# A two-layer graph network on one core: side jobs placed in other slots, two buffers for the transposed input, other PSUM banks in the last two turns

## The chip, the core and the metric

The kernel runs on one core of a Trainium2 chip. The metric is the device time of one execution in microseconds (us); the median of several runs is compared. TensorE is called PE here, VectorE DVE, ScalarE ACT, GpSimd POOL and SyncE SP, as in the profile.

## What is computed

16 graphs of 512 nodes with 128 features go through two attention layers, each followed by a residual sum and a layer norm.

```python
def layer0(x, adj, ...):                       # 4 heads of 32
    adj = where(row of adj is empty, 1e-6, adj)
    support = (x @ weight) split into heads
    f1, f2 = support . weight_u, support . weight_v
    w = leaky_relu(f1 + f2, 0.2)               # 512 x 512 for each head
    masked = w @ adj                           # 512 x 512 x 512 for each head
    attn = softmax(where(masked != 0, masked, -inf))
    return tanh(attn @ support + bias + x @ proj_w.T + proj_b)

def layer1(x, mask, ...):                      # dense attention
    q, k, v = relu(x @ W* + b*)
    h = clip(q @ k.T * mask, 0, 9e13) - 9e15 * (1 - mask)
    return softmax(h) @ v

x = layernorm(x + layer0(x, adj))
x = layernorm(x + layer1(x, adj))
```

## The kernel before

Every engine's instruction stream is written out by hand; no scheduler moves anything. A loop over **turns** g = -1 to 17 (`turns`, class `Turn`) pipelines three graphs: turn g masks the head tiles of graph g, finishes layer 0 of graph g-1 and starts its layer 1, finishes layer 1 of graph g-2, and prepares graph g+1. A turn has 20 **slots** s. Slots 0 to 3 hold the four tiles of dense scores (128 rows by 512) of graph g-2, slots 4 to 19 the 16 tiles of head scores (4 heads of 4 row blocks). Turn 1 has no dense tiles and turn 16 no head tiles.

In a slot, PE (L457 to L482) computes the scores of tile s (`head_scores`: eight products, four with `w_hi` and four with `w_lo`, the two halves of a float split into two rounded parts), transposes the tile of three slots before (`flip_tile`) and then, if the table names one for this slot, does a **side job**. DVE masks the tile and finds its maximum, ACT takes the exponential (`exp_tile`) and copies the transposed tile out of PSUM (`copy_flipped`). Tiles rotate over four `score` banks and two `flip` banks.

The side jobs stand in the tables of L72 to L77. `f2` and `f1` make the logit terms of graph g+1, `sp0` and `sp1` its supports and skip terms, from the transposed input `xT_sb`; `o0` to `o3` are the four products of the dense probabilities with v; `x1t` transposes the result of layer 0, and `q`, `k`, `v` are its projections. `first_sp0` and `first_sp1` are the supports of graph 0, made in turn 0. All of them use one PSUM bank, `side`, and go by two counters: `s_side` counts jobs done by PE, `s_side_read` jobs read, so a job waits until the one before it has been read. A support is read by ACT first (`side_out`, L502, which stands behind the slot's exponential in ACT's order) and then by DVE (`bias_skip`, L738); the `o` jobs are read by DVE (`dense_out`, L757).

`head_values` (L406, slot 3) multiplies the four transposed head probabilities with the supports into the bank `headsT`, and `heads_job` (L415, slot 5) transposes the result back. DVE and ACT work on it in place (scale, skip, tanh, residual L713, statistics) until `centre_x1` (L718, slot 9). POOL makes `w_lo` (L848, two instructions for each head, behind DVE's rounding `w_hi`, L646), `cap`, `adj_r` and the inverse standard deviations. SP issues the loads in this order in a turn: xT of g+1 (L320, which waits until the last support job of the graph before has been done, since there is one `xT_sb`), the adjacency of g+1 (L338), the store of f2 and its four broadcast loads (L342, L349), x, the output.

Of the kernel before, what the change touches and what calls it, by code (L numbers as in the profile page):

```python
# [30 lines left out]
P = 128  # L31
# [10 lines left out]
HEADS = 5  # L42

# [13 lines left out]
STATS2 = {5: ("o0", (0,)), 6: ("o1", (1,)), 7: ("o3", (2, 3))}  # L57
WRITE_OUT = 16
# [18 lines left out]
SECOND_JOBS = {4: "first_sp0", 5: "first_sp1", 7: "f2", 9: "sp0", 10: "sp1", 11: "f1"}  # L77


class Turn:  # L80


    def __init__(self, g, before):
# [4 lines left out]
        self.dense = 2 <= g <= GRAPHS + 1  # L88
        self.next = g < GRAPHS - 1
# [3 lines left out]
        if self.dense:  # L93
            jobs.update(DENSE_JOBS)
        if self.prev:
            jobs.update(PREV_JOBS)
# [15 lines left out]
    def due_now(self, s, lag):  # L112


        return [s - lag] if self.has_tile(s - lag) else []
# [31 lines left out]
def build(nc, x, xT, adj, w0, u0, v0, bias0, projT, proj_b, wvT, bv, wkT, bk, wqT, bq, out):  # L147
    with ExitStack() as ctx:  # L148
# [28 lines left out]
        xT_sb = sb("xT_sb", [P, N])  # L177
# [64 lines left out]
        s_xT = sem("xT_loaded")  # L242
# [51 lines left out]

        def loads(graph, parity):

            return (graph - parity) * 8 + (16 if parity else 0)
# [8 lines left out]
        def _(sp):  # L306
            def load(dst, src):
                sp.dma_start(dst, src).then_inc(s_weights, 16)

            sp.dma_start(wp[:, 0:P], w0).then_inc(s_uv, 16)  # L310
            sp.dma_start(uv_row[:, 1, :], v0.broadcast_to([P, P])).then_inc(s_uv, 16)

            for t in turns():
                g, q = t.g, 1 - t.p
                if t.next:

                    if t.heads:
                        sp.wait_ge(s_side, (t.side["first_sp1"] if g == 0 else t.before.side["sp1"]) + 1)
                        sp.nop(nofuse=True)
                    sp.dma_start(xT_sb[:], xT[bass.ds(g + 1, 1)].rearrange("o f n -> (o f) n")).then_inc(s_xT, 16)  # L320
# [30 lines left out]

                if t.heads:
# [11 lines left out]
        def _(pe):  # L364
# [15 lines left out]
            def dense_scores(t, s, i):  # L380
                pe.wait_ge(s_side_read, t.before.side["k"] + 1)
# [36 lines left out]
            def side_job(t, name):  # L418
                if name in ("f2", "sp0", "sp1"):
                    pe.wait_ge(s_xT, (t.g + 2) * 16)  # L420
# [7 lines left out]
                if due(t.side[name]):  # L428
                    pe.wait_ge(s_side_read, t.side[name])
                if name == "f2":  # L430
                    for b in range(NB):
                        mm = nc.tensor.matmul(side[b * D:(b + 1) * D, 0:P], w_f[:], xT_sb[:, b * P:(b + 1) * P],
                                              start=True, stop=True, tile_position=(0, b * D))
                elif name in ("sp0", "sp1", "first_sp0", "first_sp1"):
                    for b in range(2):
                        at = (2 * int(name[-1]) + b) * P
                        mm = nc.tensor.matmul(side[:, b * 2 * P:(b + 1) * 2 * P], xT_sb[:, at:at + P], wp[:],  # L437
# [6 lines left out]
                elif name in ("q", "k"):  # L444
                    mm = nc.tensor.matmul(side[:], (wq_sb if name == "q" else wk_sb)[:], x1T[:], start=True, stop=True)  # L445
                elif name == "v":
                    for b in range(NB):
                        mm = nc.tensor.matmul(side[:, b * P:(b + 1) * P], x1T[:, b * P:(b + 1) * P], wv_sb[:],  # L448
                                              start=True, stop=True)
                else:  # L450
                    i = int(name[1])
                    for b in range(NB):
                        mm = nc.tensor.matmul(side[:, 0:P], probT[t.group(DENSE)][:, i, b * P:(b + 1) * P], v_sb[:, b, :],  # L453
# [5 lines left out]
            for t in turns():  # L459
                if t.g < 0:  # L460
                    side_job(t, "f2")
                    pe.wait_ge(s_w_f_wide, 1)
                    for h in range(H):
                        nc.tensor.matmul(f2_wide[h][:], w_f_wide[:, h * P:(h + 1) * P], xT_sb[:],
# [4 lines left out]
                for s in range(SLOTS):  # L469
# [9 lines left out]
                    if s == VALUES and t.prev:  # L479
                        head_values(t)  # L480
                    if s == HEADS and t.prev:
                        heads_job(t)  # L482

        @block.scalar
        def _(act):
            def side_out(t, name):
# [10 lines left out]
                elif name == "k":  # L497
                    op = nc.scalar.activation(kT[:], side[:], ACT.Relu, bias=bk_col[:, 0:1])
# [59 lines left out]
            for t in turns():  # L558
                g, q = t.g, 1 - t.p
                for s in range(SLOTS):  # L560
                    if s == TANH and t.prev:
# [36 lines left out]
                    if s == VALUES and t.prev:  # L598
# [8 lines left out]
        def _(dve):  # L607
# [134 lines left out]
            def bias_v(t):  # L742

                dve.wait_ge(s_side, t.side["v"] + 1)
                nc.vector.tensor_tensor(v_sb[:], side[:].rearrange("p (b n) -> p b n", b=NB),
# [3 lines left out]
            def dense_out(t, name):  # L749
# [7 lines left out]
                nc.vector.scalar_tensor_tensor(out=y2[:, i, :], in0=side[:, 0:P], scalar=d_recip[:, i:i + 1],  # L757
# [18 lines left out]
            for t in turns():  # L776
                g, q = t.g, 1 - t.p
                for s in range(SLOTS):
                    if s == ROW_SCALE and t.next:
# [19 lines left out]
                    if s in ROUND_AHEAD and g >= 0:  # L799
# [143 lines left out]
```

## Time and profile before

| | us |
|---|---|
| median of 3 runs | 974.89 (974.78 to 975.32) |
| profiled execution, its own time | 973.87 |
| its span, first to last instruction | 972.1 |
| PE busy | 900.9 (93%) |
| ACT busy | 703.2 (72%) |
| DVE busy | 690.1 (71%) |
| POOL busy | 413.8 (43%) |

Busy time is read from the page, the place of a wait from the timeline of an engine: a line there is a run of equal instructions with its start, its length, and in brackets the time for which the engine sat idle before it and who ended that. The starts of `head_values` show the turns: they stand at 69.07 (turn 1), 122.85 (turn 2), 180.35, ... 813.52 (turn 14), 871.04 and 924.03 us, so a full turn takes 57.5 us.

### The profile page before, as it was taken

The page shows a single profiled execution, that of the slowest core. Times are in us where ns is not written, and L with a number is a line of the kernel's source. Part 1 is how long each engine was busy: PE and PEld are TensorE (multiplying, and loading weights), DVE is VectorE, ACT ScalarE, POOL GpSimd, SP SyncE. Part 2 cuts the span into 40 slices and gives each one's busy share as a digit, 9 for nine tenths or more (in the row PEclk, how much of TensorE's full clock was granted, in tenths as well). Part 3 has the DMA queues.
Part 4 walks back from the last instruction along what each step waited for, and adds up shares of the span by engine and source line. Part 5 has one row for each costly group of instructions (what it writes and reads, how often), then busy time and mean ns, then how long its engine had stood idle before and what let it go on. Part 6 is the DMA issues. An engine that isn't in the chain of part 4 may idle for free. (4 is left out here: it accounts for less than half of the span.)

```text
span 972.1 us, 15898 instructions
## 1 busy us (share of the span) xinstructions
PE 900.9 (93%) x5080; PEld 682.8 (70%) x5080; DVE 690.1 (71%) x1725; ACT 703.2 (72%) x1488; POOL 413.8 (43%) x276
## 2 busy tenths in 40 slices
PE   5798999999999999999999999999999999999965
PEld 3667777676877767677776777767677776768734
DVE  4467676776777678776767877677687767778744
ACT  4677777767778786787877777777777877777632
POOL 1454444453434534453552444445344454445110
PEclk9999999999999999999999999999999999999987
DMA  2333020302222021222202222020222203100000
GB/s 81 88 82 103 5 58 12 86 27 70 55 66 57 1 80 43 66 58 64 59 2 71 53 65 58 24 76 24 69 55 66 58 1 89 35 11 13 11 12 11
DMA packets 63346, 47.75 MB, mean 49 GB/s; under 512 B 2720, under 2 KB 53024, under 8 KB 63264
## 3 DMA queue, kind: packets, MB, share of 16 engines
q1 hardware_dynamic: 62832, 46.15, 17.8%
q8 instruction: 42, 0.69, 0.3%
q10 hardware_dynamic: 432, 0.59, 0.2%
q14 instruction: 40, 0.33, 0.1%
HBM read 41.55 MB, written 5.18 MB: 48 GB/s over the span
## 5 line engine op out<-in xcount | busy, mean ns | idle before, releaser
L848 POOL TENSOR_TENSOR w_lo<-w,w_hi 128x1024 fp32r<-128x1024 f32 x126 | 297.3, 2381 | 388.4 <-DVE w_hi L646 388.4
L375 PE MATMUL score<-adj_r,w_hi 128*128 128x512 f32 x1024 | 313.7, 428 | 4.2 <-DVE w_lo L655 3.0
L614 DVE TENSOR_SCALAR zero_pen<-score 128x512 bf16<-128x512 f32 x256 | 175.6, 686 | 143.3 <-PE score L375 140.9
L375 PE MATMUL score<-adj_r,w_lo 128*128 128x512 f32 x1024 | 277.1, 392 | 0.0
L523 ACT ACTIVATE prob<-neg_h,neg_max 128x512 f32<-128x512 f32 x256 | 184.0, 719 | 120.1 <-DVE neg_max L624 118.1
L534 ACT COPY probT<-flip 128x512 f32<-128x512 f32 x320 | 185.1, 579 | 79.5 <-PE flip L394 78.2
L375 PEld LDWEIGHTS score<-adj_r,w_lo 128*128 128x128 f32 x1024 | 192.8, 188 | 44.1
L375 PEld LDWEIGHTS score<-adj_r,w_hi 128*128 128x128 f32 x1024 | 178.8, 190 | 56.5 <-issue 27.3
L394 PEld LDWEIGHTS flip<-ident,prob 128*128 128x128 f32 x1280 | 159.2, 140 | 70.0 <-issue 30.1
L551 ACT ACTIVATE w<-f_all,f,row_scale 128x512 f32<-128x512 f32 x252 | 200.3, 815 | 2.9 <-DMA f_all<-f_rows_dram 2.9
L624 DVE CUSTOM_DVE_ANT_0 neg_h<-score,zero_pen 128x512 f32<-128x512 f32 x256 | 177.0, 691 | 33.7 <-DVE zero_pen L614 0.6
L394 PE MATMUL flip<-ident,prob 128*128 128x128 f32 x1280 | 192.4, 273 | 2.6 <-ACT probT L534 1.7
L646 DVE CAST w_hi<-w 128x2048 fp32r<-128x2048 f32 (+1 forms) x65 | 78.2, 1203 | 4.0 <-ACT w L551 2.3
L453 PE MATMUL side<-v_sb,probT 128*128 128x128 f32 x512 | 69.5, 279 | 5.0 <-DVE y L757 3.7
L453 PEld LDWEIGHTS side<-v_sb,probT 128*128 128x128 f32 x512 | 63.1, 194 | 6.4 <-ACT probT L534 3.4
L383 PE MATMUL score<-kT,qT 128*128 128x512 f32 x128 | 66.0, 602 | 0.0
L519 ACT ACTIVATE prob<-neg_h,d_neg_max 128x512 f32<-128x512 f32 x64 | 46.3, 723 | 24.0 <-DVE d_neg_max L640 24.0
L406 PE MATMUL headsT<-probT,xw 128*32 128x512 f32 x512 | 58.2, 595 | 4.8 <-ACT probT L534 4.8
L855 POOL TENSOR_SCALAR var_eps<-mean_var 128x4 f32<-128x4 f32 x32 | 7.5, 234 | 104.7 <-DVE mean_var L690 104.7
L437 PE MATMUL side<-wp,xT_sb 128*128 128x256 f32 x128 | 34.1, 389 | 17.4 <-DVE xw L738 17.4
L878 POOL TENSOR_SCALAR cap<-adj_sb 128x2048 bf16<-128x2048 f32 x16 | 30.4, 1901 | 46.5 <-issue 46.3
L902 POOL TENSOR_SCALAR adj_r<-adj_sb,row_zero 128x512 fp32r<-128x512 f32 x64 | 44.0, 706 | 11.4 <-DVE row_scale L792 9.7
(77 smaller groups left out, 736.9 us busy)
## 6 DMA issues: line engine op xcount, KB each, us to landing
adj_sb<-in_adj SPq DMA_DIRECT2D x15, 1024.0 KB, 5.9
f_all<-f_rows_dram SPq DMA_DIRECT2D x60, 256.0 KB, 9.7
xT_sb<-in_xT SPq DMA_DIRECT2D x16, 256.0 KB, 3.1
x_sb<-in_x SPq DMA_DIRECT2D x16, 256.0 KB, 4.5
out<-out_sb SPq DMA_DIRECT2D x16, 256.0 KB, 2.5
f_rows_dram<-f_rows SPq DMA_DIRECT2D x15, 64.0 KB, 1.5
adj_sb<-in_adj ACTq DMA_DIRECT2D x2, 256.0 KB, 6.5
adj_sb<-in_adj SPq DMA_DIRECT2D x2, 256.0 KB, 7.1
```

Of the source, the lines that this page charges most:

```text
L375: mm = nc.tensor.matmul(score[s % RING][:], part[:, b, i * P:(i + 1) * P], adj_r[t.p][:, b, :], start=(part is w_hi[k] and b == 0), stop=( ...
L383: nc.tensor.matmul(score[s % RING][:], qT[:, i * P:(i + 1) * P], kT[:], start=True, stop=True).then_inc(s_score, 1)
L394: mm = nc.tensor.transpose(flip[s % 2][:, b * P:(b + 1) * P], prob[s % RING][:, b * P:(b + 1) * P], ident[:])
L406: mm = nc.tensor.matmul(headsT[h * D:(h + 1) * D, :], support[o][:, b, h * D:(h + 1) * D], probT[h][:, :, b * P:(b + 1) * P], start=(b == ...
L453: mm = nc.tensor.matmul(side[:, 0:P], probT[t.group(DENSE)][:, i, b * P:(b + 1) * P], v_sb[:, b, :], start=(b == 0), stop=(b == NB - 1))
L523: op = nc.scalar.activation(prob[s % RING][:], neg_h[s % RING][:], ACT.Exp, scale=-1.0, bias=neg_max[t.p][:, i, h:h + 1], accum_out=sums[t ...
L534: nc.scalar.copy(probT[t.group(s)][:, s % NB, :], flip[s % 2][:]).then_inc(s_probT, 1)
L551: nc.scalar.activation(w[h % 2][:, b, :], f2, ACT.Prelu, scale=row_scale[p][:, b:b + 1], bias=f1[p][:, b, h:h + 1], alpha=SLOPE).then_inc( ...
L614: nc.vector.tensor_scalar(zero_pen[s % 2][:], score[s % RING][:], 0.0, -BIG, ALU.is_equal, ALU.mult).then_inc(s_pen, 1)
L624: nc.vector.tensor_tensor_reduce(neg_h[s % RING][:], score[s % RING][:], zero_pen[s % 2][:], -1.0, BIG, ALU.add, ALU.min, neg_max[t.p][:, ...
L646: nc.vector.tensor_copy(w_hi[h % 2][:, lo:hi, :], w[h % 2][:, lo:hi, :])\
L848: nc.gpsimd.tensor_tensor(w_lo[h % 2][:, part, :], w[h % 2][:, part, :], w_hi[h % 2][:, part, :].bitcast(F32), ALU.subtract).then_inc(s_lo, 1)
```

## The change

Jobs are put in other slots: `sp0` goes from slot 9 to 8, `sp1` stays in 10, `f1` goes from 11 to 12, and `x1t`, `q`, `k`, `v` go from 13, 15, 16, 17 to 14, 16, 17, 18. In turn 0 `first_sp1` goes from 5 to 6, `sp1` to 11, `f1` to 12. `xT_sb` becomes two buffers with a semaphore each; the first two graphs' loads are issued without a wait, and that of graph g+2 behind the f2 loads of turn g. Turn 1 (`SECOND`) gets its last three transposes of turn 0 in slots 4 and 5 instead of 0 to 2, and `head_values` and what follows three slots later. In turns 16 and 17 the side jobs go to other banks (`bank`): `o0` to `o3` to the four score banks, `k` to `headsT`, `v` to a flip bank; in turn 16 they stand in slots 4, 5, 7 and 8, and the statistics of layer 1's output come behind `centre_x1`. On DVE the row scales and f1 of a slot are written behind the slot's mask instead of ahead of it.

```diff
+SECOND = 1
+SECOND_LATER = 3
+END_STATS2 = {10: ("o3", (0, 1, 2, 3))}
-NEXT_JOBS = {3: "f2", 9: "sp0", 10: "sp1", 11: "f1"}
+NEXT_JOBS = {3: "f2", 8: "sp0", 10: "sp1", 12: "f1"}
+END_DENSE_JOBS = {4: "o0", 5: "o1", 7: "o2", 8: "o3"}
-PREV_JOBS = {13: "x1t", 15: "q", 16: "k", 17: "v"}
+PREV_JOBS = {14: "x1t", 16: "q", 17: "k", 18: "v"}
+SECOND_FLIPS = {4: (-3, -2), 5: (-1,)}
+SECOND_COPIES = {4: (-2, -1)}
...
+        def bank(t, name):
+            if t.g < GRAPHS:
+                return side
+            return {"k": headsT, "v": flip[0], "o0": score[0], "o1": score[1], "o2": score[2],
+                    "o3": score[3]}.get(name, side)
...
-                    if t.heads:
-                        sp.wait_ge(s_side, (t.side["first_sp1"] if g == 0 else t.before.side["sp1"]) + 1)
-                        sp.nop(nofuse=True)
-                    sp.dma_start(xT_sb[:], xT[bass.ds(g + 1, 1)].rearrange("o f n -> (o f) n")).then_inc(s_xT, 16)
+                    if g < 1:
+                        load_xT(g + 1)
...
+                if g + 2 < GRAPHS:
+                    sp.wait_ge(s_side, (t.side["first_sp1"] if g == 0 else t.before.side["sp1"]) + 1)
+                    sp.nop(nofuse=True)
+                    load_xT(g + 2)
...
-                pe.wait_ge(s_side_read, t.before.side["k"] + 1)
+                pe.wait_ge(s_side_read, t.before.side["v" if t.g > GRAPHS else "k"] + 1)
...
+                into = bank(t, name)
+                if into is not side and name[0] == "o":
+                    pe.wait_ge(s_masked, t.tile(DENSE + int(name[1])) + 1)
+                elif into is not side:
+                    pe.wait_ge(s_side_read, t.side["x1t"] + 1)
+                    pe.wait_ge(s_probT, t.tile(DENSE + NB - 1) + 1)
+                elif due(t.side[name]):
                     pe.wait_ge(s_side_read, t.side[name])
```

PE, a full turn, from `sp0` (L437, then L468) on. Before, with `sp1` one slot behind and `f1` (L440) one more:

```order
L437 MATMUL side<-wp,xT_sb 128x256 x2
L375 MATMUL score<-adj_r,w_hi 128x512 x4
L375 MATMUL score<-adj_r,w_lo 128x512 x4
L394 MATMUL flip<-ident,prob 128x128 x4
L437 MATMUL side<-wp,xT_sb 128x256 x2
L375 MATMUL score<-adj_r,w_hi 128x512 x4
L375 MATMUL score<-adj_r,w_lo 128x512 x4
L394 MATMUL flip<-ident,prob 128x128 x4
L440 MATMUL side<-ident,f_rows 128x128
```

The same place of the changed kernel, from `sp0` to `sp1`:

```order
L468 MATMUL side<-wp,xT_sb 128x256 x2
L399 MATMUL score<-adj_r,w_hi 128x512 x4
L399 MATMUL score<-adj_r,w_lo 128x512 x4
L418 MATMUL flip<-ident,prob 128x128 x4
L399 MATMUL score<-adj_r,w_hi 128x512 x4
L399 MATMUL score<-adj_r,w_lo 128x512 x4
L418 MATMUL flip<-ident,prob 128x128 x4
L468 MATMUL side<-wp,xT_sb 128x256 x2
```

Two slots of scores and transposes stand between them instead of one, and as many between `sp1` and `f1`.

PE, from the last slot of turn 0 into turn 1 (f2 is L432, then L463; `head_values` is L406, then L430). Before:

```order
L375 MATMUL score<-adj_r,w_hi 128x512 x4
L375 MATMUL score<-adj_r,w_lo 128x512 x4
L394 MATMUL flip<-ident,prob 128x128 x16
L432 MATMUL side<-xT_sb,w_f 32x128 x4
L406 MATMUL headsT<-probT,xw 32x512 x16
L375 MATMUL score<-adj_r,w_hi 128x512 x4
L375 MATMUL score<-adj_r,w_lo 128x512 x4
```

The same place of the changed kernel:

```order
L418 MATMUL flip<-ident,prob 128x128 x4
L463 MATMUL side<-xT_sb,w_f 32x128 x4
L399 MATMUL score<-adj_r,w_hi 128x512 x4
L399 MATMUL score<-adj_r,w_lo 128x512 x4
L418 MATMUL flip<-ident,prob 128x128 x8
L399 MATMUL score<-adj_r,w_hi 128x512 x4
L399 MATMUL score<-adj_r,w_lo 128x512 x4
L418 MATMUL flip<-ident,prob 128x128 x4
L399 MATMUL score<-adj_r,w_hi 128x512 x4
L399 MATMUL score<-adj_r,w_lo 128x512 x4
L430 MATMUL headsT<-probT,xw 32x512 x16
```

Twelve of the sixteen transposes and `head_values` stand behind scores of turn 1 that they stood ahead of.

PE, turn 16, from the last transposes on (the `o` products are L453, then L484; q and k L445, then L476; v L448, then L479). Before:

```order
L394 MATMUL flip<-ident,prob 128x128 x4
L453 MATMUL side<-v_sb,probT 128x128 x8
L443 MATMUL side<-ident,x 128x128 x4
L445 MATMUL side<-x1T,wq_sb 128x512
L445 MATMUL side<-x1T,wk_sb 128x512
L448 MATMUL side<-wv_sb,x1T 128x128 x4
```

The same place of the changed kernel:

```order
L418 MATMUL flip<-ident,prob 128x128 x4
L484 MATMUL score<-v_sb,probT 128x128 x8
L474 MATMUL side<-ident,x 128x128 x4
L476 MATMUL side<-x1T,wq_sb 128x512
L476 MATMUL headsT<-x1T,wk_sb 128x512
L479 MATMUL flip<-wv_sb,x1T 128x128 x4
```

The order is the same; the banks differ, and with them what each job waits for.

## Rows read from the trace of the kernel before

**Rows 1.** The page, part 1: engine, busy us, share of the span, instructions.

```profile
PE 900.9 (93%) x5080; PEld 682.8 (70%) x5080; DVE 690.1 (71%) x1725; ACT 703.2 (72%) x1488; POOL 413.8 (43%) x276
```

**Rows 2.** Waits of PE: waiting line, releaser, us in total, times, longest us.

```profile
PE side L437 <- DVE xw L738: 17.4, 16, 1.5
PE side L440 <- DVE xw L738: 11.1, 14, 0.8
```

**Rows 3.** Timeline of PE, turn 6, slots 9 to 11: start, us, instruction, count.

```profile
374.03 0.60 PE L394 MATMUL flip<-ident,prob 128*128 128x128 f32 x4
374.46 1.03 PE L437 MATMUL side<-wp,xT_sb 128*128 128x256 f32 x4
375.14 1.27 PE L375 MATMUL score<-adj_r,w_hi 128*128 128x512 f32 x4
...
377.16 0.60 PE L394 MATMUL flip<-ident,prob 128*128 128x128 f32 x4
378.91 1.10 PE L437 MATMUL side<-wp,xT_sb 128*128 128x256 f32 x4 [1.16 <-DVE xw L738]
379.67 1.28 PE L375 MATMUL score<-adj_r,w_hi 128*128 128x512 f32 x4
...
383.09 0.33 PE L440 MATMUL side<-ident,f_rows 128*128 128x128 f32 x1 [0.78 <-DVE xw L738]
```

**Rows 4.** Timeline of DVE, turn 6: the read of o3, the read of sp0.

```profile
371.42 0.35 DVE L757 SCALAR_TENSOR_TENSOR y<-side,d_recip,x 128x128 f32<-128x128 f32 x1
...
378.34 0.43 DVE L738 TENSOR_TENSOR xw<-side,bias_row 128x256 f32<-128x256 f32 x1 [1.60 <-ACT xw L502]
```

**Rows 5.** Timeline of ACT, turn 0: the first row sum of the second adjacency.

```profile
29.76 0.63 ACT L593 ACTIVATE scrap<-adj_sb 128x512 bf16<-128x512 f32 x1 [7.64 <-DMA adj_sb<-in_adj]
```

**Rows 6.** Timeline of PE, turn 0: f2 in slot 7, then slot 8 up to its transposes.

```profile
32.75 0.65 PE L432 MATMUL side<-xT_sb,w_f 128*32 128x128 f32 x8 [4.88 <-DVE xw L738]
33.33 2.08 PE L375 MATMUL score<-adj_r,w_hi 128*128 128x512 f32 x4
...
36.60 0.60 PE L394 MATMUL flip<-ident,prob 128*128 128x128 f32 x4
```

**Rows 7.** Timeline of POOL: `w_lo` of the first head of turn 1.

```profile
64.96 4.67 POOL L848 TENSOR_TENSOR w_lo<-w,w_hi 128x1024 fp32r<-128x1024 f32 x2 [8.09 <-DVE w_hi L646]
```

**Rows 8.** Timeline of PE: end of turn 0, `head_values` and slots 4 and 8 of turn 1.

```profile
64.30 1.17 PE L394 MATMUL flip<-ident,prob 128*128 128x128 f32 x8
...
69.07 3.64 PE L406 MATMUL headsT<-probT,xw 128*32 128x512 f32 x32 [0.32 <-ACT probT L534]
72.64 1.19 PE L375 MATMUL score<-adj_r,w_hi 128*128 128x512 f32 x4
...
82.33 1.20 PE L375 MATMUL score<-adj_r,w_hi 128*128 128x512 f32 x4 [1.23 <-POOL w_lo L848]
```

**Rows 9.** The page, part 5, the logits on ACT: busy us, mean ns | idle before.

```profile
L551 ACT ACTIVATE w<-f_all,f,row_scale 128x512 f32<-128x512 f32 x252 | 200.3, 815 | 2.9 <-DMA f_all<-f_rows_dram 2.9
```

**Rows 10.** Timeline of PE, turns 16 and 17: o2; x1t, k, v, dense scores; o2, o3.

```profile
933.52 1.13 PE L453 MATMUL side<-v_sb,probT 128*128 128x128 f32 x8 [1.63 <-DVE y L757]
...
940.21 0.66 PE L443 MATMUL side<-ident,x 128*128 128x128 f32 x4 [3.70 <-DVE x L718]
...
944.40 2.08 PE L445 MATMUL side<-x1T,wk_sb 128*128 128x512 f32 x2 [0.78 <-ACT qT L496]
947.25 2.08 PE L448 MATMUL side<-wv_sb,x1T 128*128 128x128 f32 x8 [0.78 <-ACT kT L498]
949.12 4.53 PE L383 MATMUL score<-kT,qT 128*128 128x512 f32 x8
...
962.07 1.13 PE L453 MATMUL side<-v_sb,probT 128*128 128x128 f32 x8 [0.28 <-DVE y L757]
963.93 1.13 PE L453 MATMUL side<-v_sb,probT 128*128 128x128 f32 x8 [0.73 <-DVE y L757]
```

**Rows 11.** Timeline of DVE, turn 16: the residual sum.

```profile
935.15 0.69 DVE L713 TENSOR_TENSOR headsT<-headsT,x_sb 128x512 f32<-128x512 f32 x1
```

More of the change, by code:

```diff
@@ L497, in side_out @@
                 elif name == "k":
-                    op = nc.scalar.activation(kT[:], side[:], ACT.Relu, bias=bk_col[:, 0:1])
+                    op = nc.scalar.activation(kT[:], bank(t, name)[:], ACT.Relu, bias=bk_col[:, 0:1])
                 else:
@@ L560, in _ @@
                 for s in range(SLOTS):
-                    if s == TANH and t.prev:
+                    if s == TANH + t.later and t.prev:
                         act.wait_ge(s_pre, g)
@@ L597, in _ @@
                             logits(t, g, t.p, unit, b)
-                    if s == VALUES and t.prev:
+                    if s == VALUES + t.later and t.prev:
                         act.wait_ge(s_value, g)
@@ L756, in dense_out @@
                 dve.wait_ge(s_dinv, NB * (t.g - 2) + i + 1)
[L757 removed]
+                nc.vector.scalar_tensor_tensor(out=y2[:, i, :], in0=bank(t, name)[:, 0:P], scalar=d_recip[:, i:i + 1],
                                                in1=x1[:, i, :], op0=ALU.mult, op1=ALU.add)\
@@ L778, in _ @@
                 for s in range(SLOTS):
+                    if s in ROUND_AHEAD and g >= 0:
+                        round_at(t, ROUND_AHEAD[s])
+                    if s == 1 and g == 0:
+                        dve.wait_ge(s_weights, weights_loaded)
+                        nc.vector.tensor_tensor(bias_row[:], bias_rows[:, 0, :], bias_rows[:, 1, :],
+                                                ALU.add).then_inc(s_bias, 1)
+                    if t.has_tile(s):
+                        if s < NB:
+                            mask_dense(t, s)
+                        else:
+                            find_zeros(t, s)
+                            mask_head(t, s)
+                    if s == HEADS + t.later and t.prev:
+                        scale_heads(t)
+                        add_skip(t)
+                    if t.dense and t.job.get(s, "")[:1] == "o":
+                        dense_out(t, t.job[s])
+                    if t.job.get(s, "")[-3:-1] == "sp":
+                        bias_skip(t, t.job[s])
+                    if t.job.get(s) == "v":
+                        bias_v(t)
                     if s == ROW_SCALE and t.next:
@@ L836, in _ @@
                         head_scales(t)
-                    if s in STATS2 and t.dense:
-                        job, blocks = STATS2[s]
+                    stats2_at = END_STATS2 if g == GRAPHS else STATS2
+                    if s in stats2_at and t.dense:
+                        job, blocks = stats2_at[s]
                         dve.wait_ge(s_side_read, t.side[job] + 1)
@@ L882, in _ @@
                         split_lo(t.unit(1), 1, 1)
-                if t.prev:
+                if t.prev and not t.later:
                     inverse_std(mean_var, var_eps, rstd, s_stats, s_eps, s_rstd, g)
```

66 lines of the change are left out of this document (27 added, 39 removed).

## The prediction

> **What bounds the kernel now.** I read the page's busy shares first, then the waits of PE, then PE's timeline at the places named there. PE is busy for 93% of the span, no other engine for more than 72% [rows 1], so what counts is where PE stands still or does the same work slower. Two waits come back in every full turn: 16 before a support job and 14 before `f1`, 28.5 us in all [rows 2]. The timeline shows what they cost. `sp0` starts 0.43 us after the start of the transposes ahead of it; `sp1` starts 1.75 us after them, so it comes 1.32 late, and its scores start 0.76 behind it against 0.68 behind `sp0` [rows 3]. `f1` has an idle time of 0.78 [rows 3]; since modelled ends of matmuls overlap, idle time reads low (1.16 shown for the 1.32 of `sp1`), and I put `f1` at 0.95. A full turn thus loses 1.32 + 0.08 + 0.95 = 2.35 us. The reason: `sp0` starts at 374.46 and its last reader, DVE's add, runs from 378.34 to 378.77 [rows 3, 4]. That is 4.3 us after the product began, because ACT's copy stands behind the exponential of the same slot; DVE itself was idle for 1.60 before the add [rows 4]. The next job on the bank arrives one slot later and waits.
>
> The rest of the loss lies at the two ends: 4.88 us before f2 in turn 0, where ACT sat 7.64 us for the second adjacency [rows 5, 6]; 1.23 in turn 1 [rows 8]; 1.63, 3.70, 0.78, 0.78, 0.28 and 0.73 in turns 16 and 17 [rows 10].
>
> **Steady turns (2 to 14, 13 of them).** No instruction is added or removed; jobs are moved. With two slots between `sp0` and `sp1`, the second can start 0.68 for the job, 2.02 + 0.35 for one slot and 1.94 + 0.43 for the next = 5.4 us after the first (the scores take 2.02 behind a job, some 0.08 less without, and a transpose with no job behind it holds PE for about 0.35). The reader needs 4.3, so 1.1 us are spare. Between `sp1` and `f1` it is the same 5.4, but DVE then has one masked tile more between the two adds; I leave 0.5 spare there. `sp0` itself moves up a slot, to about 372.2, and waits for the read of o3, which ends at 371.77 [rows 3, 4]: 0.4 spare. So all three waits go, 13 x 2.35 = 30.6 us. What is late next: `k` waits for ACT's read of `q`, and ACT runs a little behind in slots 12 to 17, because the rounding of head 3 and with it tile 12 wait for ACT's logits of slot 11; my walk gives 0.0 to 0.3 a turn, and as much is won back before `head_values`, where the bank copies of the turn's end come earlier against PE. I count both at nothing. `f1` behind the mask of slot 12 costs DVE nothing; `x1t`, now in slot 14, needs it some 0.7 later than it is there. POOL gets w_hi of head 3 about when it did, but PE reaches slot 16 some 2.4 us earlier; about 0.4 is left. Bounds for the turn: 1.8, if two of these margins turn out short by 0.3 each, and 2.6, if waits beside them vanish as well. In SP's queue the xT load moves behind the four f2 loads and ahead of x; nobody waits for either within 10 us, and this costs nothing.
>
> **Turn 0.** The adjacency load of graph 1 no longer stands behind an xT load that waits for `first_sp1`. It goes out with the weights, so ACT's 7.64 vanish [rows 5]. PE reaches f2 at 32.75 - 4.88 = 27.9, and 0.4 earlier as `first_sp1`, one slot later, no longer waits. f2 then waits for the add of `first_sp1`, whose copy stands behind the exponential of slot 6: I take 1.2 us, between 0 and the 1.6 that DVE spent on such a copy in rows 4. f2 starts at 28.7 instead of 32.75: 4.05 won. Behind the long idle time PE ran slowly: slot 8's scores took 3.27 us up to the transposes where 2.02 is usual [rows 3, 6]. That is 1.2 more. The second `sp1` wait of this turn (the first table row has 16 for 14 full turns) is worth 0.5. Together 5.75.
>
> **Turn 1.** Here the change adds a wait. PE used to spend the end of turn 0 on 16 transposes, f2 and `head_values`, and began slot 4 at 72.64 [rows 8]. Now only four transposes and f2 stand ahead of it, until about 64.30 + 0.44 + 0.45 = 65.2, while w_lo of that slot is done at 64.96 + 4.67 = 69.63 [rows 7]. PE stands for 4.4 us, and starts slot 4 only 3.0 earlier. It owes what it left out: three transposes (1.3) and `head_values` (3.64 [rows 8]). Queued behind the wait is ACT as well: its copy of the first moved transposes comes only when PE has done slot 4, and five logits at 0.815, 4.1 us [rows 9], and an exponential, a row sum, the copy of f2 and two more copies, which I estimate at 0.5 each, lie between that copy and the last one, which `head_values` needs: 6.6 us, against 4.7 on PE (a transposed tile and two slots of 2.0 with theirs, 0.44), so a second wait of 1.9. Slot 8 started at 82.33 after a wait of 1.23 [rows 8]: 72.64 + 8.1 without it and without the 0.35 of `heads_job`. Now it starts at 69.65 + 8.1 + 1.3 + 3.64 + 1.9 = 84.6, and at 85.8 if PE runs slowly behind the idle time as in rows 6 (1.2). I take the slow case, since 4.88 and 3.70 of idle time both had slow rows behind them: x1t's successors took 2.08 each [rows 10]. So slot 8 comes 3.5 later, `heads_job` adds 0.4, and the turn wins back its own 2.1 of `sp1` and `f1`: a loss of 1.8, between 0 and 4.
>
> **Turns 16 and 17.** With a bank for each o product, none waits for the read of the one before. o2's product and read stood between tanh and the residual sum, from 933.52 to 935.15 [rows 10, 11]; they leave the path, and `heads_job` comes 0.45 earlier, as o1 does not wait. x1t comes 2.1 us earlier (1.6 to 2.6). q to k to v are 2.85 apart; back to back, as v and the scores are now, it is 1.87 [rows 10]. That saves 2 x 0.98; the new wait of the dense scores for v's read takes one DVE pass of 0.69 [rows 11] and some 0.3 around it back. Net 3.1. In turn 17 the waits 0.28 and 0.73 go [rows 10]: 1.0. Together 4.1 (2.5 to 6.5; the slow clock may last shorter, as PE is busier there).
>
> **Sum.** 30.6 + 5.75 - 1.8 + 4.1 = 38.6. The profiled execution took 973.87; 973.87 - 38.6 = 935.2. The median of the runs is 1.0 above the profiled one: 936.
>
> **A rule weighed.** o1, o2 and o3 follow each other on the one bank slot by slot, and none of them has a row among the repeated waits [rows 2]; only jobs with two readers in a chain wait. The Trainium skill, Perfetto Trace Analysis, Optimization Strategy, says that the same gap repeating on the engine that should be saturated can mean that there is not enough SBUF or PSUM for the next tile. By that rule one bank is too few, turns 2 to 14 still have one, and the gap would move to other jobs.
>
> **Rivals.** (1) The wait moves on with the bank: distance pays for `sp1`, but `sp0` behind o3, `f1`, `k` or slot 16 stop instead, and half of the 30.6 comes back: 936 + 15 = 951. The small margins (0.4, 0.5, 0.4) speak for it; against it that the reader needs 4.3 of 5.4. The skill's rule above is this case. (2) The moved f1 turns against the kernel, in slots 11 to 16: DVE rounds head 3 and masks tile 12 ahead of f1, and the rounding waits for ACT. If DVE comes through there L later than I walked it, PE stops at `f1`, x1t or slot 16 for L - 0.5 in each of 13 turns. With 8 us won at the ends, it is slower than before from L = 3.6 on; at 4.2 it gives 984. Against it: DVE and ACT are busy for 71 and 72% [rows 1], and nothing of that size queues there. (3) The ends pay nothing: the early load slows the first loads, turn 1 costs 4 or more, the slow clock stays. 936 + 8 = 944. (4) The waits were not on the path, and only idle time moves: 975. Against it: PE runs back to back between them.
>
> **How the numbers follow.** The forecast 0.70, rival 1 0.14, rival 3 0.10, rival 2 0.04, rival 4 0.02. The bounds of the terms give 13 x 1.8 to 13 x 2.6, 4 to 6.5, 0 to -4 and 2.5 to 6.5, which hardly all fall on one side; with rival 3 inside I give 929 to 946. A difference under 0.2%, 2 us, is about what a measurement of this kernel cannot tell from none. Faster 0.94, same 0.02, slower 0.04.
>
> **What would show it.** Right: the adds to `xw` no longer lead PE's list of waits, full turns of about 55.2 us between two starts of `head_values`, an idle time of 4 to 5 us before slot 4 of turn 1 with POOL's w_lo as releaser, f2 of turn 0 near 28.7, and x1t about 3.3 us behind the last o product's end or more. Wrong: a new repeated wait before `sp0`, `f1`, `k` or a score of slot 16, or a slot 8 of turn 1 that comes earlier against turn 0's end than now.

## The result, and the profile after

The changed kernel takes 952.76 us (median of 4 runs, 951.62 to 953.23) against 975.11 for the kernel before on the same chip (4 runs, 974.78 to 976.78): a ratio of 0.9766, with a 95% interval of 0.9749 to 0.9783. The sign was right; 22.3 us are won, where 38.6 were forecast, and the time lies 7 us above the range. The profiled execution took 951.62 with a span of 949.8. All lines of rows below give start or total in us first.

The page, part 1 (engine, busy us, share, instructions; compare [rows 1]), and PE's waits (waiting line, releaser, us in total, times, longest; compare [rows 2]):

```profile
PE 901.0 (95%) x5080; PEld 683.9 (72%) x5080; DVE 702.5 (74%) x1725; ACT 696.7 (73%) x1488; POOL 413.0 (43%) x276
```

```profile
PE side L476 <- ACT qT L527: 8.5, 14, 0.6
PE side L463 <- DMA xT_sb<-in_xT: 8.3, 1, 8.3
PE side L474 <- DVE f L849: 5.4, 13, 0.7
PE side L474 <- DVE x L749: 5.1, 2, 4.9
PE score L399 <- POOL w_lo L880: 4.4, 1, 4.4
```

The repeated waits of `sp1` and `f1` are gone, as forecast. Two new ones have taken half of their place: `k` (L476) waits in 14 turns for ACT's read of `q`, and `x1t` (L474) in 13 turns for DVE's read of `f1`, the line `f` L849. By the page DVE is busy 12 us longer than before, although it does the same 1725 instructions. That is the thread to pull.

PE's timeline of one full turn of the changed kernel, slots 10 to 17 (start, us, instruction, count, idle time before and its releaser):

```profile
373.66 1.03 PE L468 MATMUL side<-wp,xT_sb 128*128 128x256 f32 x4
...
379.10 0.27 PE L471 MATMUL side<-ident,f_rows 128*128 128x128 f32 x1
...
383.36 0.60 PE L418 MATMUL flip<-ident,prob 128*128 128x128 f32 x4
384.30 0.63 PE L474 MATMUL side<-ident,x 128*128 128x128 f32 x4 [0.34 <-DVE f L849]
...
389.34 1.02 PE L476 MATMUL side<-x1T,wq_sb 128*128 128x512 f32 x2
...
392.03 0.60 PE L418 MATMUL flip<-ident,prob 128*128 128x128 f32 x4
393.25 1.12 PE L476 MATMUL side<-x1T,wk_sb 128*128 128x512 f32 x2 [0.62 <-ACT qT L527]
```

`sp1` and `f1` start without a wait. A job stands 0.43 behind the start of the transposes ahead of it when nothing stops it [rows 3]; here x1t stands 0.94 and k 1.22 behind them. They come 0.50 and 0.79 late.

DVE and POOL in the same place:

```profile
380.07 1.23 DVE L677 CAST w_hi<-w 128x2048 fp32r<-128x2048 f32 x1
381.21 0.68 DVE L645 TENSOR_SCALAR zero_pen<-score 128x512 bf16<-128x512 f32 x1
382.03 0.69 DVE L655 CUSTOM_DVE_ANT_0 neg_h<-score,zero_pen 128x512 f32<-128x512 f32 x1
...
382.64 1.16 DVE L841 TENSOR_SCALAR row_zero<-rowsum 128x4 f32<-128x4 f32 x1
383.72 0.16 DVE L844 TENSOR_SCALAR row_scale<-rowsum 128x4 f32<-128x4 f32 x1
383.98 0.17 DVE L849 TENSOR_TENSOR f<-side,row_scale 128x16 f32<-128x16 f32 x1
```

```profile
381.38 4.74 POOL L880 TENSOR_TENSOR w_lo<-w,w_hi 128x1024 fp32r<-128x1024 f32 x2 [5.34 <-DVE w_hi L677]
```

`row_zero` compares 4 numbers per partition with zero. It takes 1.16 us, and ends at 383.80. POOL's row holds two instructions of 2.37 each, so the first of them ends at about 383.75. One line of the source in each kernel (times, then ns min/median/max) shows that this is no single case; the first line is the kernel before, the second the changed one:

```profile
L789 DVE TENSOR_SCALAR row_zero<-rowsum x16: 165/166/170, 10.8 to 844.8; 128x4 f32<-128x4 f32 x16
```

```profile
L841 DVE TENSOR_SCALAR row_zero<-rowsum x16: 170/1156/1167, 10.8 to 833.7; 128x4 f32<-128x4 f32 x16
```

Before, `row_zero` stood ahead of the rounding of head 3, while POOL was idle. Now it stands behind the rounding and one mask, and by then POOL has begun to work on the rounded half.

Where the 22.3 us of span came from, by the starts of `head_values` in the two traces:

| stretch | before | after | won | forecast |
|---|---|---|---|---|
| start to `head_values` of turn 2 | 122.85 | 123.62 | -0.8 | 3.95 |
| 13 turns, `head_values` of turn 2 to that of turn 15 | 748.2 (57.55 each) | 732.8 (56.37 each) | 15.4 | 30.6 |
| turn 15 to `head_values` of turn 16 | 52.99 | 53.01 | 0.0 | 0 |
| from there to the end | 48.07 | 40.33 | 7.7 | 4.1 |

The four rows are not equally sure. The traces of e2_k_later and e4_one_bank_end, below, run the same program as the changed kernel up to `head_values` of turn 2, and need 126.7 and 123.3 us for it where the changed kernel took 123.6; the 13 turns behind it agree within 0.2 us where the program is the same. So one trace decides a turn, but not a difference of 3 us in the first row.

### The profile page after: what moved, and what is told of

It reads as the page before. It is cut to its first block and busy times, and to the rows that moved or that the text cites. A ratio compares the mean times of both kernels' runs of the same rounds, so it can differ in the third digit from the quotient of the medians.

```text
span 949.8 us, 15899 instructions
## 1 busy us (share of the span) xinstructions
PE 901.0 (95%) x5080; PEld 683.9 (72%) x5080; DVE 702.5 (74%) x1725; ACT 696.7 (73%) x1488; POOL 413.0 (43%) x276
## 5 line engine op out<-in xcount | busy, mean ns | idle before, releaser
L430 PE MATMUL headsT<-probT,xw 128*32 128x512 f32 x512 | 58.2, 595 | 2.4 <-ACT probT L565 2.4
L484 PE MATMUL side<-v_sb,probT 128*128 128x128 f32 x448 | 59.5, 276 | 0.0
L484 PEld LDWEIGHTS side<-v_sb,probT 128*128 128x128 f32 x448 | 54.4, 192 | 0.1
L554 ACT ACTIVATION_READ_ACCUMULATOR prob<-neg_h,neg_max 128x1 f32 x256 | 48.6, 190 | 0.0
```

The costliest lines, as they stand in the source:

```text
L430: mm = nc.tensor.matmul(headsT[h * D:(h + 1) * D, :], support[o][:, b, h * D:(h + 1) * D], probT[h][:, :, b * P:(b + 1) * P], start=(b == ...
L484: mm = nc.tensor.matmul(into[:, 0:P], probT[t.group(DENSE)][:, i, b * P:(b + 1) * P], v_sb[:, b, :], start=(b == 0), stop=(b == NB - 1))
L554: op = nc.scalar.activation(prob[s % RING][:], neg_h[s % RING][:], ACT.Exp, scale=-1.0, bias=neg_max[t.p][:, i, h:h + 1], accum_out=sums[t ...
```

## The experiments

The theory to test (A): the late place of `row_zero` is what cost the second half of the gain, because POOL's running `w_lo` holds it up; x1t and k both wait as a consequence. The rivals: the waits come from the one support bank, whatever DVE does (B), or the longer instruction lies beside other work (C). Times are medians; a ratio is against runs of the kernel before on the same chip, whose median moved from 975 to 980 between chips, so turn lengths and spans of the profiled executions are compared across chips.

| kernel | us | ratio [95%] | span | usual full turn |
|---|---|---|---|---|
| the change | 952.76 | 0.9766 [0.9749, 0.9783] | 949.8 | 56.3 |
| e1_rows_early | 933.65 | 0.9546 [0.9514, 0.9577] | 931.1 | 54.93 |
| e2_k_later | 940.98 | 0.9603 [0.9565, 0.9641] | 940.0 | 55.28 |
| e3_no_shift | 949.71 | 0.9703 [0.9674, 0.9732] | 948.5 | 56.3 |
| e4_one_bank_end | 960.73 | 0.9819 [0.9780, 0.9858] | 957.2 | 56.3 |
| e5_one_more | 952.11 | 0.9710 [0.9677, 0.9744] | 948.2 | 56.05 |
| e6_rows_no_shift | 929.59 | 0.9483 [0.9445, 0.9520] | 928.0 | 54.94 |
| e7_two_xT | 971.66 | 0.9932 [0.9896, 0.9967] | 969.6 | 57.5 |
| e8_late_block | 990.85 | 1.0107 [1.0072, 1.0143] | 987.4 | 58.46 |
| e9_one_more_psum | 935.60 | 0.9582 [0.9546, 0.9618] | 933.8 | 55.07 |
| e10_first_slots | 928.17 | 0.9501 [0.9473, 0.9528] | 926.2 | 54.94 |
| e11_f1_early | 939.07 | 0.9619 [0.9602, 0.9636] | 939.5 | 55.20 |

### The two factors back to their old place

```
+                    if s == ROW_SCALE and t.next and g >= 1:
+                        dve.wait_ge(s_rowsum, NB * (g + 2) - 2)
...
+                        nc.vector.tensor_scalar(row_zero[:], rowsum[:], 0.0, None, ALU.is_equal).then_inc(s_rows, 1)
...
+                        nc.vector.tensor_scalar(row_scale[q][:], rowsum[:], 0.0, ZERO_ROW, ALU.is_gt,
+                                                ALU.max).then_inc(s_rows, 1)
                     if s in ROUND_AHEAD and g >= 0:
                         round_at(t, ROUND_AHEAD[s])
```

The same lines are gone from their place behind the mask in these turns; the product for f1 stays there.

> The changed kernel, but in turns 1 to 14 DVE works out row_zero and row_scale ahead of the rounding of head 3, as the kernel before did; only the product for f1 stays behind the mask of slot 12. Theory A (row_zero is held up by POOL's w_lo, which by then has begun, and this late DVE makes both x1t and k wait): row_zero is back from 1.16 to 0.17 us, f1 is read about 1.0 earlier, x1t's repeated wait of 0.34 to 0.69 is gone, the exponentials of slots 12 and 13 follow without 1.4 to 1.6 of idle time on ACT, and k's wait falls from 0.62 to under 0.25. Turns of 55.3 to 55.6 us, 939 to 943 us in all. Theory B (k waits because three slots between x1t's and q's reads on ACT don't do for the one bank, whatever DVE does): x1t's wait goes, k's 0.6 stays; 945 to 948 us. Theory C (row_zero's length lies beside other work): 951 to 954 us.

Measured 933.65 us, turns of 54.93. The source line of `row_zero` and DVE's timeline of a full turn, then POOL's:

```profile
L814 DVE TENSOR_SCALAR row_zero<-rowsum x14: 164/166/167, 98.0 to 812.9; 128x4 f32<-128x4 f32 x14
```

```profile
373.10 0.17 DVE L814 TENSOR_SCALAR row_zero<-rowsum 128x4 f32<-128x4 f32 x1
373.17 0.17 DVE L817 TENSOR_SCALAR row_scale<-rowsum 128x4 f32<-128x4 f32 x1
373.24 1.23 DVE L677 CAST w_hi<-w 128x2048 fp32r<-128x2048 f32 x1
...
375.81 0.17 DVE L859 TENSOR_TENSOR f<-side,row_scale 128x16 f32<-128x16 f32 x1
```

```profile
374.55 4.76 POOL L890 TENSOR_TENSOR w_lo<-w,w_hi 128x1024 fp32r<-128x1024 f32 x2 [5.35 <-DVE w_hi L677]
```

No wait of x1t for `f`, nor of k for `q`, is left among PE's repeated waits: two instructions of 0.17 us, moved past one cast and one mask, are worth 1.4 us in each turn. Theory A holds in kind, B and C fall. Its number was too small (939 to 943 expected), because I had added up idle times, 0.34 and 0.62, and these read low: against the usual 0.43 the two jobs came 0.50 and 0.79 late. And the bank is still one bank, with the same jobs in the same slots.

### k and v one slot later

```
-PREV_JOBS = {14: "x1t", 16: "q", 17: "k", 18: "v"}
+PREV_JOBS = {14: "x1t", 16: "q", 18: "k", 19: "v"}
```

> The changed kernel with k in slot 18 and v in slot 19 (one slot later each), DVE as it is. If k's wait for the read of q is a cost of its own that distance removes, its 13 x 0.62 = 8 us go, while x1t's wait stays: 944 to 946 us. If the wait only moves on with the one bank (to v, to the dense scores of slot 0 or to the o products), there is a new repeated wait of about 0.6 there and at most 2 us are won: 951 to 953 us.

Measured 940.98 us, turns of 55.28: 1.0 less each, more than the 0.62 of idle time, as in the run before. PE's list no longer has k in it, while x1t's wait for `f` is as it was (5.4 us in 13 turns). So k's wait is a matter of distance on ACT, and distance alone removes it; it did not move on to v, to the dense scores or to the o products. How thin k's margin is, the timeline of ACT in e1_rows_early tells: the read of q is

```profile
384.30 0.68 ACT L527 ACTIVATE qT<-side,bq_col 128x512 f32<-128x512 f32 x1
```

and ends 3.02 behind the start of q on PE (381.96); k follows it at 3.12. In the changed kernel the same read ends at 393.20, 3.86 behind its q. ACT's exponentials of two tiles wait for the masks that the 1 us on DVE pushed back (idle times of 1.43 and 1.60 ahead of them at 382.76 and 385.64), and the reads that stand behind them in ACT's queue are late by most of it.

### One instruction more, from SBUF and from PSUM

```
+                        if g >= 1:
+                            nc.vector.tensor_scalar(row_test[:], rowsum[:], 0.0, None, ALU.is_equal)
                         dve.wait_ge(s_side, t.side["f1"] + 1)
```

on the kernel of e1_rows_early, behind the mask; the second kernel reads `side[:, 0:NB]` in place of `rowsum[:]`, behind the wait. Nobody reads `row_test`.

> The kernel of e1_rows_early with one instruction more on DVE that nobody reads: the same comparison of 128x4 numbers as row_zero, into a tile of its own, ahead of the product for f1, in turns 1 to 14. Theory A (a small instruction that only touches SBUF is held there until POOL's running w_lo instruction ends): it takes about 1.1 us instead of 0.17, f1 is read about 1 us later, the waits of x1t and k are back, turns of 56.3 us, and the time is that of the changed kernel, 949 to 953 us. Rival (what e1_rows_early won came from the order of f1's factors, not from a hold): it takes 0.17, DVE has room for it, 932 to 936 us.

> The kernel of e1_rows_early with one instruction more on DVE, as in e5_one_more, of the same form, size and place, but it reads its 128x4 numbers from the support bank in PSUM instead of from SBUF. If what is held in e5_one_more is the way to SBUF that DVE shares with POOL (f's product, which has one factor in PSUM, took 0.17 at this place in e1_rows_early while w_lo ran), it takes about 0.17, no wait comes back, turns of 55.0 to 55.2, 932 to 937 us. If any such instruction at this place is held, it takes 1.1 again: 949 to 953 us.

The source line of the added instruction in e5_one_more, and in e9_one_more_psum:

```profile
L858 DVE TENSOR_SCALAR row_test<-rowsum x14: 1149/1160/1166, 101.4 to 831.5; 128x4 f32<-128x4 f32 x14
```

```profile
L860 DVE TENSOR_SCALAR row_test<-side x14: 156/157/159, 100.0 to 817.5; 128x4 f32<-128x4 f32 x14
```

The same operation, size, output and place, once 1.16 and once 0.16 us. In both, POOL's `w_lo` is running (from 381.29 for 4.76 where `row_test` starts at 382.55; from 375.07 for 4.76 where it starts at 376.34). With the first the time is 952.11 (span 948.2, where e1_rows_early had 931.1), and k waits in 14 turns as in the changed kernel (7.6 us in all). PE's list has x1t waiting for `f` in 3 turns only, and in the others x1t stands 0.6 behind its transposes: `f` starts 1.07 behind the held instruction and not 1.34, without `row_scale` between them, and the turns are 56.05, not 56.3. With the second the time is 935.60, and neither wait is among PE's repeated ones.

So it is not any small instruction at this place that is held: with its input in PSUM the same operation passes, and so do the masks and f's product, which take one input from PSUM (0.68, 0.69 and 0.17 beside the same `w_lo`). All of these write to SBUF. Nor is every instruction held that reads SBUF alone. Layer 1's `d_neg_max`, in the changed kernel, is a TENSOR_SCALAR too, on one number per partition, from SBUF to SBUF; 26 of its 64 cases lie wholly beside a running `w_lo`, and none takes longer than 157 ns:

```profile
L671 DVE TENSOR_SCALAR d_neg_max<-d_max x64: 153/154/157, 120.6 to 937.9; 128x1 f32<-128x1 f32 x64
```

What sets it apart from `row_zero` (one number for four, a product for a comparison) no run here varied. The kernel before has one held instruction already, in DVE's timeline of turn 1: `head_scale`, with both inputs in SBUF, takes 0.17 or 0.18 in its other 15 cases, and here ends 0.03 behind the second `w_lo` instruction of [rows 7] (69.63):

```profile
67.47 2.19 DVE L677 SCALAR_TENSOR_TENSOR head_scale<-neg_max,recip 128x16 f32<-128x16 f32 x1
```

The Trainium skill, SBUF — State Buffer, SBUF: two separate sides, describes this: DVE and GpSimd share a pair of SBUF ports, locked for a whole instruction; a GpSimd operation takes it, or a DVE operation in a two-port mode or with two SBUF inputs (this one only against a GpSimd operation that reads SBUF), and whichever starts second waits until the other is done. The traces agree: the end of the hold, 383.80, is the end of POOL's first `w_lo` instruction within 0.1 us, and not of the pair, and `head_scale` has two SBUF inputs. That `row_zero` runs in a two-port mode is shown by no run here. The Trainium skill, SBUF — State Buffer, Who interferes with whom, says "Issue order, not op shape, decides who blocks"; here the order was indeed what the change turned round, and e9_one_more_psum shows that for this operation the operand's place decides too.

### The whole block early, and late on the kernel before

The changed kernel with the whole block (factors and f's product) ahead of the rounding:

> The changed kernel with DVE's whole block (row_zero, row_scale and f1's product) ahead of the rounding of head 3 in turns 1 to 14, as in the kernel before; every job in its new slot. In e1_rows_early f1 is ready on PE at 372.53 and DVE comes to that place at 373.10. If that 0.6 holds, DVE does not wait for f1, the turns take 54.9 us as in e1_rows_early, and the move of the block, not the slots, is all that the changed kernel lost there: 932 to 936 us. If DVE stops for f1, the rounding behind it is late, slot 16 waits for w_lo, and the turns are 55.3 us or more: 938 us or more.

Measured 939.07, turns of 55.20: neither of the two. Of the 8.4 us by which the span is longer than that of e1_rows_early, 4.7 lie ahead of `head_values` of turn 2, where single traces differ; the turns make up the rest. DVE does not stop for PE, but with f's product between the factors and the cast, the cast starts 0.48 behind `row_zero` instead of 0.14 in e1_rows_early, and POOL's `w_lo`, which slot 16 needs, follows it:

```profile
379.21 0.17 DVE L814 TENSOR_SCALAR row_zero<-rowsum 128x4 f32<-128x4 f32 x1
379.29 0.16 DVE L817 TENSOR_SCALAR row_scale<-rowsum 128x4 f32<-128x4 f32 x1
379.55 0.17 DVE L822 TENSOR_TENSOR f<-side,row_scale 128x16 f32<-128x16 f32 x1
379.69 1.23 DVE L677 CAST w_hi<-w 128x2048 fp32r<-128x2048 f32 x1
```

```profile
380.99 4.76 POOL L894 TENSOR_TENSOR w_lo<-w,w_hi 128x1024 fp32r<-128x1024 f32 x2 [5.68 <-DVE w_hi L677]
```

`w_lo` ends at 385.75, and slot 16's scores start at 385.81, 0.48 behind their transposes instead of 0.35; k comes 0.50 behind its own instead of 0.43. So moving the product behind the mask was right, by 0.27 a turn; only the factors should have stayed.

The kernel before with the whole block behind the mask, jobs in their old slots:

> The kernel before with one edit: DVE's block for row_zero, row_scale and f1 behind the mask of slot 12 instead of ahead of the rounding of head 3, as in the changed kernel; jobs in their old slots. Theory A: row_zero takes 1.16 instead of 0.17, f1 is read about 2.5 us too late for x1t in slot 13, and each of 13 turns loses 1.9 to 2.8: 1000 to 1012 us. Without a hold the block costs only the rounding and one mask ahead of it, and f1 comes about 1.5 late: 990 to 997 us. If DVE's order is free there, 974 to 977 us.

Measured 990.85 us, 1.07% slower than before; `row_zero` has a median of 1147 ns, and a full turn takes 58.46 instead of 57.51. The hold is there in the old slots too, and this edit alone turns against the kernel, but by half of what I expected: the time lies in the range that I gave for no hold, while the 1147 ns show the hold. x1t comes 1.35 behind its transposes where 0.43 is usual, so 0.92 late. I had placed x1t of slot 13 one slot's work too early. That is 12.4 us in 13 turns; another 2.4 of the 15.3 by which the span is longer lie ahead of `head_values` of turn 2, and were not followed up.

### Turn 0 and turn 1

Two xT buffers and their loads alone, on the kernel before:

> The kernel before with the two xT buffers and their loads alone; all jobs in their old slots. It measures the term of turn 0. By the forecast f2 of that turn starts at 28 to 29 instead of 32.75 us and the slow scores of slot 8 are gone: 4.5 to 5.5 us won, 969 to 971 us. If the clock stays low behind shorter waits too, as in the changed kernel, 2.5 to 3.5 are won: 971 to 973 us. If an xT load in front of the others holds up the first turn, nothing: 974 to 976 us.

971.66 us, 2.5 us of span won, so the time is that of the case with a low clock, 971 to 973. Slot 8 is not what was slow, though: f2 now starts without a wait, and slot 8 runs at the full clock (compare [rows 6]):

```profile
29.12 0.60 PE L401 MATMUL flip<-ident,prob 128*128 128x128 f32 x4
29.66 0.43 PE L440 MATMUL side<-xT_sb,w_f 128*32 128x128 f32 x8
30.01 1.20 PE L382 MATMUL score<-adj_r,w_hi 128*128 128x512 f32 x4
```

From the first scores (18.30) to `head_values` of turn 1 (65.52) it takes 47.2 us, against 51.7 before: 4.5, the lower end of what I expected. Of this, 1.0 is lost because the first scores began later than before, and another 1.0 from `head_values` of turn 1 to that of turn 2 (54.8 instead of 53.8), which was not followed up. In the changed kernel `first_sp1` is in slot 6, one slot nearer to f2, and f2 waits:

```profile
17.37 2.07 PE L399 MATMUL score<-adj_r,w_hi 128*128 128x512 f32 x4 [2.19 <-DVE w_lo L686]
19.24 1.80 PE L399 MATMUL score<-adj_r,w_lo 128*128 128x512 f32 x4
...
30.50 0.43 PE L463 MATMUL side<-xT_sb,w_f 128*32 128x128 f32 x8 [1.75 <-DVE xw L769]
30.85 1.94 PE L399 MATMUL score<-adj_r,w_hi 128*128 128x512 f32 x4
32.60 1.91 PE L399 MATMUL score<-adj_r,w_lo 128*128 128x512 f32 x4
```

The last two rows are at half the clock, 1.2 instead of 2.4 GHz (granted 0.53 on average from 30.85 to 34.50), behind an idle time of only 1.75, and so are the first two (0.53 from 17.37 to 21.00). The slow first scores do not belong to the change: e4_one_bank_end, the same program up to turn 16, has them at the full clock behind a longer idle time:

```profile
18.46 1.19 PE L398 MATMUL score<-adj_r,w_hi 128*128 128x512 f32 x4 [2.63 <-DVE w_lo L685]
```

Turn 1 without the shift, on the changed kernel and on e1_rows_early (`SECOND = 1` becomes a number that no turn has):

> The changed kernel with turn 1 like the other full turns (its transposes, head_values, heads_job, tanh and centring not three slots later). By the trace of the changed kernel, slot 18 of turn 0 to slot 8 of turn 1 takes 26.7 us against 22.3 before, 4.5 more. If that is the shift's price, the wait of 4.4 before slot 4 and the slow clock behind it go, and the time is 3.5 to 5 us less: 948 to 949 us. By the forecast's sum (a loss of 3.9 by the shift against 2.1 won at sp1 and f1) it is also 4 less. If the shift pays for itself (the wait stands elsewhere in turn 1 without it, since ACT's first exponentials wait for f2_all), it is the same or slower: 952 to 955 us.

> The kernel of e1_rows_early with turn 1 like the other full turns. By the forecast's sum the shift costs 3.9 in PE's waits; by the traces of the changed kernel and of e3_no_shift, whose spans differ by 1.3 with a first xT load 0.9 later in the second, it costs about 2. Expected 929 to 932 us, 1.5 to 4 below e1_rows_early; if the shift pays once f1 is early, 933 to 936 us.

949.71 and 929.59 us. From the start to `head_values` of turn 2 the first won 1.4 (122.2 against 123.6), the second 3.4 (118.9 against 122.3 in e1_rows_early), and its whole span is 3.1 shorter. The 1.4 is less than what traces of one program differ by up to there; of the second, all four times (928.95 to 930.32) lie under all four of e1_rows_early (932.85 to 936.99), on another chip. With the rows early the shift thus costs about what the forecast had put on it, 3.9; why the changed kernel shows less of it was not followed up. Its two waits came as forecast (4.4 and 1.9), the slow clock between them too (granted 0.50), while behind the second, of 1.74, the clock was full:

```profile
66.77 2.08 PE L399 MATMUL score<-adj_r,w_hi 128*128 128x512 f32 x4 [4.40 <-POOL w_lo L880]
68.64 1.91 PE L399 MATMUL score<-adj_r,w_lo 128*128 128x512 f32 x4
70.35 1.84 PE L418 MATMUL flip<-ident,prob 128*128 128x128 f32 x8
...
78.05 3.64 PE L430 MATMUL headsT<-probT,xw 128*32 128x512 f32 x32 [1.74 <-ACT probT L565]
```

Then turn 0's first two support jobs one slot earlier, on top of e6_rows_no_shift:

> The kernel of e6_rows_no_shift with first_sp0 and first_sp1 of turn 0 in slots 3 and 5 instead of 4 and 6. In e7_two_xT, with first_sp1 in slot 5, f2 did not wait; in e6_rows_no_shift it waits 1.75 for the add of first_sp1, and slot 8 then runs slowly (some 1.6 more). If the distance between first_sp1 and f2 is what counts: f2 without a wait, 927 to 928.5 us (2 to 3 below in the ratio of about 0.948). If the weights come too late for slot 3, or the slow clock only moves: 929 to 931 us.

928.17 us; the profiled span is 1.8 shorter, f2 has no wait and starts at 28.77. So f2's wait is a matter of distance, but the gain in time is not shown: the intervals of the two ratios overlap, 1.8 is less than what traces of one program differ by in this stretch, and in this trace the slow clock stands in slots 4 and 5 instead of slot 8 (granted 0.50 from 19.40 to 22.82). It has the lowest median of all versions: 0.9501 [0.9473, 0.9528] of the kernel before, and a span 2.5% under that of the changed kernel.

### The ends

The changed kernel with all end jobs on the one bank and in the old slots:

> The changed kernel with turns 16 and 17 as before: every o product, k and v on the one support bank, in the slots before. It measures the term of the ends. By the forecast 4.1 us are lost (2.5 to 6.5): 955 to 959 us. By the two traces (from head_values of turn 16 to the end 48.07 before, 40.33 after) 7.7: 960 to 961 us.

960.73 us; from `head_values` of turn 16 to the end 48.2 us, against 40.3: 7.8, the number of the two traces and not of the forecast. PE's timeline of the ends after (compare [rows 10]):

```profile
923.56 1.11 PE L474 MATMUL side<-ident,x 128*128 128x128 f32 x4 [4.93 <-DVE x L749]
925.35 2.08 PE L476 MATMUL side<-x1T,wq_sb 128*128 128x512 f32 x2 [0.68 <-ACT x1T L525]
927.21 1.78 PE L476 MATMUL headsT<-x1T,wk_sb 128*128 128x512 f32 x2
928.83 1.05 PE L479 MATMUL flip<-wv_sb,x1T 128*128 128x128 f32 x8
930.67 3.70 PE L407 MATMUL score<-kT,qT 128*128 128x512 f32 x8 [0.78 <-DVE v_sb L776]
...
937.86 1.16 PE L484 MATMUL score<-v_sb,probT 128*128 128x128 f32 x8 [1.34 <-ACT probT L565]
...
940.82 2.00 PE L484 MATMUL score<-v_sb,probT 128*128 128x128 f32 x16
```

Against the kernel before: x1t 2.1 earlier behind `head_values` (14.1 instead of 16.2), x1t to the dense scores 7.1 instead of 8.9, these to the first o product 7.2 instead of 8.0, and from there to the end 11.9 instead of 15.0. v and all that follows up to the last o product run at the full clock; before, v took twice as long (2.08 for 1.05), the dense scores 4.53 for 3.70 [rows 10], and o1 fell into a second slow stretch.

## Why the prediction was wrong

**The time.** The forecast of 936 holds for e1_rows_early (933.65), the change less one detail, but only by luck: its errors at the start (3.5 too much) and at the ends and in the full turns (2.9 each too little) nearly cancel there. For the change as made, it failed by 17 us.

**Steady turns: the step that failed** is "`f1` behind the mask of slot 12 costs DVE nothing". I asked only when f1's product is needed (0.7 later; DVE has room). The block also moved two small instructions past the cast that starts POOL. They stood at nothing in the sum, and cost 1.0 us of DVE in each turn, since `row_zero` is held there by the `w_lo` instruction that the cast has started, and a turn is 1.4 us longer for it. `row_zero` itself always ran with POOL idle in the kernel before (0.17, 16 times), but its trace did show a hold: `head_scale`, 2.19 instead of 0.17 beside `w_lo` in turn 1. I did not look for it; with that row, the place of every instruction of the block against POOL's `w_lo` could have been asked for. The second failed step hangs on the first: k's wait for q's read, which I counted "at nothing", has a margin of 0.1 in e1_rows_early, and with ACT 0.8 later it became the longer wait of the two. The size of the term was right: without these, a turn is 2.6 us shorter than before (57.5 to 54.93), with 2.35 forecast and 2.6 as the upper bound; none of `sp0`, `sp1`, `f1` and slot 16 waits: `sp1` has 0.8 to spare in the changed kernel where 1.1 was set down, `f1` 0.5 as said, slot 16 0.3 in e1_rows_early for 0.4.

**Rival 1** named `k` and gave the half that came back: 951 against 952.76. Its reason was not the right one. By the Trainium skill, Perfetto Trace Analysis, Optimization Strategy, a gap that repeats can mean too little PSUM, and I had put the rival beside that rule. The traces do not agree here: e1_rows_early has the one bank and the same slots, and no repeated wait. **Rival 2** had the right place, f1's block late on DVE, but another cause (a rounding that waits for ACT) and a price of over 3 us a turn, where x1t lost 0.50; e8_late_block shows that in the old slots this edit does end on the slow side.

**Turn 0** was too large by 2.9 (5.75 against 2.9 up to the last scores of slot 18, 57.20 instead of 60.08). The load did what was said: ACT's 7.64 [rows 5] are gone. But slot 4 ran slowly in this trace (1.6; not in that of e4_one_bank_end), and so did slot 8 (1.4: 3.45 up to the transposes where 2.02 is usual), where I had called the slow clock gone; it came here behind 1.75 of idle time. f2's wait itself, 1.2 in the forecast and 1.6 at most, was of the right kind and took 1.75.

**Turn 1** was right in mechanism, place and waits, as far as one trace can show it. Slot 8 came 4.5 later against the end of turn 0, not 3.5, since the clock was low for slot 4 and eight transposes, which cost 2.3 us instead of the 1.2 set down.

**Turns 16 and 17** were 3.6 too small. x1t's 2.1 and the way to the dense scores (1.8, forecast 1.0) were near; what I left out is that shorter waits also spare slow clock: half clock from 921.9 to 928.7 only, and before from 940.8 to 951.0 and from 957.8 to 961.2. Here is the window of it (PE, PEld, DVE, ACT, POOL busy us and instructions, granted clock, DMA share, GB/s):

```profile
921.90:928.70 6.80, 4.47 (x8) 2.23 (x9) 3.64 (x16) 1.27 (x2) 1.45 (x3) 0.50 0.04 12
```

The two waits of o2 and o3 in turn 17 with the slow o1 before them were worth 3.1 instead of 1.0.

## What to carry to other kernels

When a block of instructions is moved on one engine, go through it one instruction at a time and ask what the other engines are doing at the new place: a 0.17 us helper that only touches SBUF can cost 1 us beside a running POOL instruction, while its neighbour that reads PSUM passes. Look in the trace of before for any small instruction that takes ten times its usual length once: it names the neighbour to avoid. Move what has to move (here the product) and leave the preparation where the other engine is idle. Where a wait is removed by distance, write down what is left over at each next reader: a margin of 0.1 us is a wait as soon as anything ahead of it slips.

## What was not expected of the hardware

A DVE comparison of 128x4 numbers from SBUF took 1.16 us instead of 0.17 beside POOL's `w_lo`, and 0.16 with its input in PSUM; another TENSOR_SCALAR, on 128x1 numbers from SBUF to SBUF, was not held (0.15). The granted clock fell behind an idle time of 1.75 us (slot 8 of turn 0) and stayed full behind one of 1.74 (`head_values` of turn 1). In the first scores of a launch it differed even between traces of one program: low from the start behind 2.19 of idle time in the changed kernel, full behind 2.63 in e4_one_bank_end; in e7_two_xT it was full at first behind 3.12 and low from 19.8 to 23.2. What decides between these was not settled by these runs.
